# Causal masks of a score stream on another engine, with new orders and a changed feed-forward start

## Chip, cores and metric

The program runs on the 8 NeuronCores of one Trainium2 chip, the same program on each. The metric is the device time of one execution, that of the slowest core, in microseconds (us). Cores 2b and 2b+1 share batch element b. Each holds all its 4096 tokens as keys and 2048 of them as queries: one core has the even 128-token tiles, the other the odd ones. Nothing is exchanged between cores.

## What is computed

A pre-norm layer whose attention (16 heads of 64 + 32 rotary dimensions, keys and values from a latent of 256, causal, with a constant in the denominator) and whose feed-forward part (1024 to 4096 to 1024, piecewise linear Gelu on quantised values) both start from the same normalised x. x is (4, 4096, 1024) in float32.

```python
xn = _layernorm(x, axis=-1)
x = x + attn(xn, ...) + ffn(xn, ...)

# attn
q_c, q_r = heads(x @ Wq), _rope(heads(x @ Wqr))
latent = x @ Wkvd
k_c, v, k_r = heads(latent @ Wku), heads(latent @ Wvu), _rope(x @ Wkr)
scores = jnp.einsum('bhqd,bhkd->bhqk', q, k) * scale
scores = jnp.where(causal[None, None], scores, -jnp.inf)
m = jax.lax.stop_gradient(jnp.max(scores, axis=-1, keepdims=True))
exp_scores = jnp.exp(scores - m)
denom = jnp.sum(exp_scores, axis=-1, keepdims=True)
attn = exp_scores / (denom + C)
y = jnp.einsum('bhqk,bhkd->bhqd', attn, v)
return y @ Wo

# ffn; float2fix rounds to multiples of 1/256
h = float2fix(jnp.einsum('bsd,df->bsf', x, w1) + b1)
h = float2fix(pwlin_gelu_basic(h))      # 32 pieces of width 0.25 on [-4, 4]
out = float2fix(jnp.einsum('bsf,fd->bsd', h, w2) + b2)
```

## The kernel before

All five engines run one program each, in a fixed order, and wait for each other by semaphores. Three parts follow each other.

Front, to about 165 us. SP loads x in 32 tiles of 128 tokens. VectorE takes mean and variance, ScalarE scales ("scale"), TensorE transposes ("tr"), then come the latent ("lat"), rotary keys ("kr"), first queries ("q") and rotary queries ("rope"). GpSimd issues the loads of weights and tables in the order of LOADS; the number beside each is how many x tiles must be scaled before it is issued.

Stream of scores, to about 929 us. For each of 16 heads there are two score computations. The first ("max", L1149 to L1179) has queries in partitions; VectorE reduces slots of 1024 columns to a maximum per query (L1501 to L1507), which is turned ("turn") and cut into three bfloat16 rows by GpSimd ("rows", four dependent instructions), and SP puts these as three more rows under the queries. The second ("st", L1085 to L1099) has keys in partitions. It is cut into 1088 units, 68 for each head: unit U covers one key tile of up to 512 queries, or two on the diagonal, and fills one PSUM bank of three ("passage"). ScalarE turns the bank into weights in bfloat16 (L1374) in one of seven buffers of ET. TensorE multiplies them with the values ("pv", L1223), 65 columns for each 128 queries, and adds up in a bank YB. After the last unit of a block of 512 queries ScalarE copies YB (L1383), VectorE forms the reciprocal of the denominator (L1540, L1558) and GpSimd normalises (L934). Where the query tile of a unit is the key tile itself (even kt on the diagonal), a second matmul adds -1e20 above the diagonal: identity times a triangular table (L1097). The same is done in "max" (L1176).

The order of both streams, of keys, values and queries of later heads, and of all engines in this part is written out when the program is built. The function program_orders goes through queues of work ("streams", "pvs", "rings", "late", ...) and always takes the item that by assumed durations could start first, plus a lead for each queue. Its result is a list for each engine; each engine runs down its own list. GpSimd's holds "rows", "norm" and the casts of the feed-forward weights to bfloat16 (L940).

Feed-forward, from the last head on. w1 is applied in blocks of 128 hidden rows, "hidden(tg, fc)" (8 matmuls, L1242), n = 32 tg + fc, to 512 tokens (tg) at a time. The first ten (HIDDEN) stand in the lists of the last head; VectorE empties the first six banks (L1552). After the stream TensorE does the output projection of attention, "heads_out(n)" (8 matmuls, L1260), of which n = 0 to 5 stand ahead of hidden(10), then one hidden and one projection by turns, then one hidden and one step of the second product, "second" (8 matmuls, L1276). A pair of hidden blocks is unit k:

- ScalarE: empties the banks (L1401, from k = 3), rounds by adding 49152 (L1407), finds the segment by adding another constant (L1417), and evaluates Gelu at both ends of the segment (L1427, twice).
- VectorE: difference (L1596), offset in the segment (L1588), product (L1600), sum (L1603), quantised result into one half of HQ (L1615). Between these stand "residual" (L1625), which empties a projection bank and adds x from a buffer XT, and later "total" (L1638, L1639).

GpSimd issues the loads of x for the residual (XT, L1015), the stores of its result to memory (L1027), loads it again (RL, L1020) and stores the output (L1038), all from buffers of two. SP loads w1 and w2 blocks six deep. A projection n >= 4 waits for residual n - 4, since both use one bank:

```python
            if n >= 4:
                e.wait_ge(s_oev, n - 3)
```

## Time and profile before

| | |
|---|---|
| three runs | 1445.45, 1447.15, 1582.88 us; median 1447.15 |
| the profiled execution | 1441.01 us |
| its span, slowest core (4) | 1439.5 us; the other cores 1432.1 to 1437.5 |
| mean granted TensorE clock | 0.992 to 0.994 of full speed on all cores |
| busy: TensorE matmul | 1365.3 us (95%) |
| busy: VectorE, ScalarE, GpSimd | 1156.2 (80%), 1112.0 (77%), 216.3 us (15%) |
| chain that ended last | TensorE 86%, issue 4%, VectorE 3%, DMA 3%, ScalarE 3% |

Busy time is the time in which at least one instruction of an engine was under way. Matmuls overlap, so the time that one takes is longer than the distance to the next. The chain is followed back from the last instruction, at each step to what released it. Windows and starts are in us from the start of the span.

### The profile page before, as it was taken

Reading aid. Unit: us, or ns where it says so; the run is one execution under the profiler, and the core shown is the slowest. Engines: PE = TensorE matmul, PEld = TensorE weight load, DVE = VectorE, ACT = ScalarE, POOL = GpSimd, SP = SyncE. Lnnn points to the kernel's source line nnn. Section 1 sums busy time; section 2 is a strip of 40 time slices with the busy share of each in tenths; the row PEclk is TensorE's granted clock in tenths of the full one; section 3 lists DMA queues with packets and bytes.
Section 4 is the critical chain, followed back from the end, with each engine's and each line's share of the span. In section 5 each row is a group of like instructions: output and inputs, shape, how many; then the busy total and the mean of one; then the engine's idle time right before and its main releaser. Section 6 shows DMA issues by size and latency. Waiting matters only on the chain.

```text
span 1439.5 us, 36833 instructions; the slowest of 8 cores (1432.1 to 1439.5 us)
## 1 busy us (share of the span) xinstructions
PE 1365.3 (95%) x11200; PEld 767.5 (53%) x11296; DVE 1156.2 (80%) x1373; ACT 1112.0 (77%) x1814; POOL 216.3 (15%) x404
## 2 busy tenths in 40 slices
PE   1899999999999999999999999979999999999996
PEld 1666445565666666666666666534444444444443
DVE  4586757799999999999999996199898888888851
ACT  4687328899899999999999999887777777777700
POOL 4233100111111011111101110022210000000011
PEclk9999999999999999999999999989999999999999
DMA  9864400135254342443202220167867667666674
GB/s 232 216 168 89 81 1 17 28 52 94 43 101 86 58 98 57 78 87 71 58 2 50 65 75 25 24 199 215 241 204 194 191 185 201 185 193 195 168 227 141
DMA packets 85047, 168.91 MB, mean 117 GB/s; under 512 B 29520, under 2 KB 33520, under 8 KB 84080
## 3 DMA queue, kind: packets, MB, share of 16 engines
q1 hardware_dynamic: 66448, 105.61, 26.8%
q0 software_dynamic: 18416, 60.96, 18.6%
q8 instruction: 104, 1.70, 0.5%
q14 instruction: 79, 0.65, 0.2%
HBM read 154.30 MB, written 35.65 MB: 132 GB/s over the span
## 4 chain that ended last, share of the span: by engine, by line
PE 86%; issue 4%; DVE 3%; DMA 3%; ACT 3%; POOL 0%; DVEq 0%; ACTq 0%; POOLq 0%
PE ps L1094 17%; PE ps L1172 17%; PE ps L1276 14%; PE ps L1242 13%; PE ps L1223 10%; PE ps L1081 5%; PE ps L1074 3%; DMA xts<-xt 2%; PE ps L1057 2%; PE ps L1049 2%; PE ps L1260 1%; PE ps L1113 1%; PE ps L1176 1%; PE ps L1097 1%; DVE g L1600 1%
## 5 line engine op out<-in xcount | busy, mean ns | idle before, releaser
L1374 ACT ACTIVATE et<-ps 128x512 bf16<-128x512 f32 x1088 | 580.6, 600 | 40.7 <-PE ps L1094 19.4
L1501 DVE TENSOR_REDUCE mx<-ps 128x1 f32<-128x1024 f32 x448 | 528.1, 1217 | 58.3 <-PE ps L1172 52.0
L1094 PE MATMUL ps<-qh,ka 115*128 115x512 bf16 (+3 forms) x1280 | 385.7, 347 | 1.3 <-issue 0.6
L1172 PE MATMUL ps<-ka,qh 112*128 112x512 bf16 (+1 forms) x1152 | 327.3, 367 | 4.1 <-issue 1.9
L1223 PEld LDWEIGHTS ps<-va,et 128*128 128x128 bf16 x4352 | 211.0, 97 | 107.3 <-issue 17.2
L1223 PE MATMUL ps<-va,et 128*128 128x65 bf16 x4352 | 241.4, 193 | 2.5 <-ACT et L1374 0.4
L1242 PE MATMUL ps<-xnTq,wq_sb 128*128 128x512 bf16 x998 | 241.2, 380 | 1.4
L1094 PEld LDWEIGHTS ps<-qh,ka 115*128 115x128 bf16 x1280 | 120.7, 97 | 79.4 <-issue 8.7
L1242 PEld LDWEIGHTS ps<-xnTq,wq_sb 128*128 128x128 bf16 x1024 | 99.3, 98 | 118.1 <-issue 2.5
L1401 ACT ACTIVATE t<-ps,b1t 128x512 f32<-128x512 f32 x122 | 82.4, 679 | 91.5 <-PE ps L1242 91.5
L1427 ACT ACTIVATE g<-t,biases 128x1024 f32<-128x1024 f32 x128 | 145.5, 1137 | 4.9 <-DVE hq L1615 4.4
L1172 PEld LDWEIGHTS ps<-ka,qh 112*128 112x128 bf16 x1152 | 92.9, 98 | 53.8 <-issue 19.8
L1276 PE MATMUL ps<-hq,w2c 128*128 128x512 bf16 x502 | 119.4, 379 | 0.5
L1276 PE MATMUL ps<-qc,w2c 128*128 128x512 bf16 x501 | 115.1, 379 | 1.3 <-DVE qc L1615 0.8
L934 POOL TENSOR_TENSOR ytok<-ysum,ry 128x256 bf16<-128x256 f32 x64 | 39.4, 616 | 440.4 <-DVE ry L1558 430.1
L1596 DVE TENSOR_TENSOR g<-g 128x1024 f32<-128x1024 f32 x64 | 78.3, 1224 | 31.3 <-ACT g L1427 30.9
L1504 DVE TENSOR_REDUCE mx<-ps 128x4 f32<-128x1024 f32 x64 | 77.6, 1213 | 13.3 <-PE ps L1176 13.0
L1276 PEld LDWEIGHTS ps<-qc,w2c 128*128 128x128 bf16 x512 | 50.0, 98 | 61.4 <-issue 1.2
L1603 DVE SCALAR_TENSOR_TENSOR g<-g 128x1024 f32<-128x1024 f32 x64 | 78.3, 1223 | 5.3 <-DVE g L1600 0.5
L1276 PEld LDWEIGHTS ps<-hq,w2c 128*128 128x128 bf16 x512 | 50.1, 98 | 60.4
L1588 DVE SCALAR_TENSOR_TENSOR t<-t 128x1024 f32<-128x1024 f32 x64 | 78.0, 1218 | 1.8 <-ACT t L1417 1.8
L1377 ACT ACTIVATE qc<-ps 128x512 bf16<-128x512 f32 (+1 forms) x48 | 35.4, 737 | 56.4 <-PE ps L1081 45.6
(116 smaller groups left out, 1503.6 us busy)
## 6 DMA issues: line engine op xcount, KB each, us to landing
wq_sb<-w1bf SPq DMA_DIRECT2D x128, 256.0 KB, 4.0
w2c<-w2bf SPq DMA_DIRECT2D x128, 256.0 KB, 3.7
xtile<-xb SPq DMA_DIRECT2D x24, 512.0 KB, 7.2
w1bf<-w POOLq DMA_DIRECT2D x8, 1024.0 KB, 10.2
w2bf<-w POOLq DMA_DIRECT2D x8, 1024.0 KB, 9.9
xts<-xt POOLq DMA_DIRECT2D x32, 256.0 KB, 5.1
rsd<-os POOLq DMA_DIRECT2D x32, 256.0 KB, 4.0
rl<-rsd POOLq DMA_DIRECT2D x32, 256.0 KB, 5.2
```

The source lines that it names most:

```text
L1094: ins = e.matmul(bank[:, at:at + w], KA[h % 4][0:115, kt * 128:(kt + 1) * 128], QH[h % 3][0:115, q0:q0 + w], start=True, stop=not own)
L1172: ins = e.matmul(bank[:, m:m + wd], QH[hd % 3][0:112, oi * 128:(oi + 1) * 128], KA[hd % 4][0:112, at + m - pos:at + m - pos + wd], start=T ...
L1223: ins = e.matmul(YB[:, t, :], weights(U)[:, c:c + 128], VA[(h // 2) % 2][:, kt, 65 * (h % 2):65 * (h % 2) + 65], start=(kt == 0 and t == 0 ...
L1242: ins = e.matmul(PS[:, 2048 + (n % 4) * 512:2048 + (n % 4) * 512 + 512], W1C[:, n % 6, dc, :], XNQ[:, dc, tg * 512:(tg + 1) * 512], start= ...
L1276: ins = e.matmul(out_bank(n), W2C[:, m % 6, k, :], HQ[tg % 2][:, 8 * g + k, :], start=(g == 0 and k == 0), stop=(g == 3 and k == 7))
L1374: e.activation(weights(U)[:, 0:w], bank[:, 0:w], AF.Exp, scale=SCALE96).then_inc(s_taken, 1)
L1401: e.activation(T1[:, k % 3, 512 * i:512 * i + 512], PS[:, 2048 + (n % 4) * 512:2048 + (n % 4) * 512 + 512], AF.Identity, bias=b1t[:, 2 * f ...
L1427: e.activation(g[:, k % 2, :], T2[:, k % 2, :], AF.Gelu, bias=gb[:, i:i + 1]).then_inc(s_g, 1)
L1501: return e.reduce_max(MX[:, row_of(oi), at:at + 1], bank, axis=AX.X)
L1588: e.scalar_tensor_tensor(a, T2[:, k % 2, :], ROUND - SEG, a, ALU.add, ALU.subtract).then_inc(s_v3, 1)
L1596: e.tensor_tensor(g1, g1, g0, ALU.subtract).then_inc(s_v4, 1)
L1603: e.scalar_tensor_tensor(g0, g1, -4.0, g0, ALU.mult, ALU.add).then_inc(s_v6, 1)
```

## The change

In the score stream the identity matmuls go. Instead GpSimd zeroes the weights above the diagonal after the exponential, in place, with one instruction for each unit that has such a block (one block or two). The product with the values of such a unit waits for this mask and no longer for the exponential. The planner gets a queue of masks for GpSimd, other assumed costs and other leads; the first pair of later keys and values may start earlier in head 0; LOADS has another order.

In the feed-forward part VectorE adds the rounding constant when it empties the first six banks and computes the segments and offsets of units 0 and 1 in the last head. Projections and second product follow the hidden blocks by two blocks more, and no projection beyond the first four stands ahead of hidden(10). XT, RL and OS have four buffers instead of two. The loads of w2 start in the same step as their place behind w1, and the last two stores of the output are issued by SP.

```diff
+def diagonal(unit):
+
+    return [at for kt, at, _ in unit[2] if kt % 2 == 0 and kt // 2 >= 4 * unit[1]]
...
-        begin = 12 if h == 0 else 0
+        begin = 4 if h == 0 else 0
...
-LOADS = ((('idn', 0), 0), (('kvd', 0), 0), (('csk', 0), 0), (('qr', 0), 1),
-         (('ku', 0), 3), (('kr', 0), 4), (('csk', 1), 4), (('cs', 0), 5),
-         (('tile', 0), 5), (('wq', 0), 5), (('far', 0), 6), (('const', 0), 6),
-         (('csk', 2), 8), (('vu', 0), 9), (('cs', 1), 11), (('csk', 3), 12),
-         (('cs', 2), 12), (('csk', 4), 14), (('csk', 5), 15), (('csk', 6), 22),
-         (('cs', 3), 22), (('csk', 7), 24))
+LOADS = ((('idn', 0), 0), (('kvd', 0), 0), (('csk', 0), 0), (('ku', 0), 0),
+         (('qr', 0), 1), (('kr', 0), 4), (('csk', 1), 4), (('cs', 0), 5),
+         (('tile', 0), 5), (('wq', 0), 5), (('const', 0), 7), (('csk', 2), 8),
+         (('vu', 0), 9), (('far', 0), 10), (('cs', 1), 11), (('csk', 3), 12),
+         (('cs', 2), 12), (('csk', 4), 16), (('csk', 5), 18), (('cs', 3), 20),
+         (('csk', 6), 24), (('csk', 7), 26))
...
-            return streamed(*(w for _, _, w in units[q[1]][2])) + 0.056 * sum(
-                kt % 2 == 0 and kt // 2 >= 4 * units[q[1]][1] for kt, _, _ in units[q[1]][2])
+            return streamed(*(w for _, _, w in units[q[1]][2]))
...
-            need.append(("read", ("st", q[1])))
+            need.append(("mask", q[1]) if diagonal(units[q[1]]) else ("read", ("st", q[1])))
...
-        ring_lead = 0.1 if ahead >= 1.55 else 0.06 if scored else 0.3
-        late_lead = -0.5 if due else 0.06 if scored else 0.5
-        for queue, lead in ((tiles, 0.0), (slabs, 0.0), (heads, -0.01), (rings, ring_lead),
+        ring_lead = 0.1 if ahead >= 1.5 else 0.06 if scored else 0.3
+        late_lead = -0.5 if due else 0.06 if scored else 0.55
+        for queue, lead in ((tiles, -0.05), (slabs, 0.0), (heads, -0.01), (rings, ring_lead),
                             (pair0, 0.28), (streams, 0.08),
-                            (ropes, 0.14 if not tiles else 0.12),
-                            (pvs, 0.08), (late, late_lead), (hidden, 0.08)):
+                            (ropes, 0.14 if not tiles else 0.22),
+                            (pvs, 0.08), (late, late_lead), (hidden, 0.13)):
...
+            elif queue is masks:
+                took, key = 0.33 + 0.12 * (len(diagonal(units[q[1]])) - 1), q
...
-        for fc in range(HIDDEN, 32):
-            load_w1(0, fc)
-        e.wait_ge(s_pv, len(UNITS))
-        for tg in range(1, 5):
-            for j in range(32):
-                if tg < 4:
-                    load_w1(tg, j)
-                load_w2(tg - 1, j)
+        for n in range(HIDDEN, 128 + 38):
+            if n < 128:
+                load_w1(n // 32, n % 32)
+            if n == 38:
+                e.wait_ge(s_pv, len(UNITS))
+            if n >= 38:
+                load_w2((n - 38) // 32, (n - 38) % 32)
+        for n in range(30, 32):
+            blk, ft = n // 8, n % 8
+            e.wait_ge(s_oev, 32 + n + 1)
+            e.dma_start(out=outd[ft * 128:(ft + 1) * 128, blk * 512:(blk + 1) * 512],
+                        in_=OS[:, n % 4, :]).then_inc(s_last, 16)
+        e.wait_ge(s_last, 32)
...
+        def mask(U):
+
+            at = diagonal(UNITS[U])
+            e.wait_ge(s_taken, AT_TAKEN["st", U])
+            w = weights(U)
+            if len(at) == 2:
+                block = w.rearrange("p (g c) -> p g c", c=128)[:, at[0] // 128:at[1] // 128 + 1:
+                                                              (at[1] - at[0]) // 128, :]
+            else:
+                block = w[:, at[0]:at[0] + 128]
+            e.affine_select(block, block, [[0, len(at)], [1, 128]], ALU.is_ge, zero, base=0,
+                            channel_multiplier=-1).then_inc(s_msk, 1)
...
-        load_xt(0)
-        load_xt(1)
+        for n in range(4):
+            load_xt(n)
         for n in range(32):
             e.wait_ge(s_oev, n + 1)
-            e.dma_start(out=rsd[n * 128:(n + 1) * 128, :], in_=OS[:, n % 2, :]
-                        ).then_inc(s_rs[n % 2], 16)
-            if n + 2 < 32:
-                load_xt(n + 2)
+            e.dma_start(out=rsd[n * 128:(n + 1) * 128, :], in_=OS[:, n % 4, :]
+                        ).then_inc(s_rs[n % 4], 16)
+            if n + 4 < 32:
+                load_xt(n + 4)
...
-                own = kt % 2 == 0 and kt // 2 >= 4 * qb
                 ins = e.matmul(bank[:, at:at + w], KA[h % 4][0:115, kt * 128:(kt + 1) * 128],
-                               QH[h % 3][0:115, q0:q0 + w], start=True, stop=not own)
-                if own:
-                    ins = e.matmul(bank[:, at:at + 128], idb[:], tri[:, 1, :],
-                                   start=False, stop=True)
+                               QH[h % 3][0:115, q0:q0 + w], start=True, stop=True)
...
-            e.wait_ge(s_taken, AT_TAKEN["st", U])
+            if diagonal(UNITS[U]):
+                e.wait_ge(s_msk, AT_POOL["mask", U])
+            else:
+                e.wait_ge(s_taken, AT_TAKEN["st", U])
...
-        for n in range(4, HIDDEN - 4):
-            heads_out(n)
-        for n in range(HIDDEN, 164):
+        for n in range(HIDDEN, 166):
             if n < 128:
                 hidden(n // 32, n % 32)
-            if n < 36:
-                heads_out(n - 4)
-            else:
-                second((n - 36) // 32, (n - 36) % 32)
+            if n < 38:
+                heads_out(n - 6)
+            else:
+                second((n - 38) // 32, (n - 38) % 32)
...
-            if k < 64:
+            if 3 <= k < 64:
                 rounded(k)
...
-            if k < 64:
+            if 2 <= k < 64:
                 segment(k)
...
-                            b1t[:, n:n + 1], None, ALU.add).then_inc(s_f, 1)
+                            b1t[:, n:n + 1], ROUND, ALU.add, ALU.add).then_inc(s_f, 1)
+            if n in (1, 3):
+                k = n // 2
+                if k == 0:
+                    e.wait_ge(s_pass, AT_PASS["key", 7, 7] + 1)
+                e.wait_ge(s_f, n + 1)
+                e.tensor_scalar(T2[:, k, :], T1[:, k, :], SEG - ROUND, None, ALU.add
+                                ).then_inc(s_seg, 1)
+                offset(k)
...
-            offset(k)
+            if k >= 2:
+                offset(k)
             if k >= 1:
                 interpolate(k - 1, 1)
-            n = 2 * k - 2 if 1 <= k < 4 else 2 * k - 4 if 5 <= k < 18 else None
+            n = {1: 0, 2: 2}.get(k, 2 * k - 4 if 4 <= k < 18 else None)
...
-            if k >= 20 and k % 2 == 0:
-                total((k - 20) // 2)
+            if k >= 21 and k % 2 == 1:
+                total((k - 21) // 2)
```

## Rows read from the trace of the kernel before

**Rows 1.** Busy time by stretch: start:end and length, busy us (instructions), granted clock, DMA share, GB/s.

```profile
core 4: us, PE busy (x) PEld busy (x) DVE busy (x) ACT busy (x) POOL busy (x), PEclk, DMA share, GB/s
0.00:130.00 130.00, 93.04 (x748) 66.24 (x756) 82.96 (x206) 90.61 (x127) 45.31 (x56) 0.99 0.73 186
130.00:300.00 170.00, 164.82 (x1249) 88.98 (x1260) 116.44 (x123) 96.90 (x177) 20.03 (x36) 1.00 0.18 34
300.00:928.00 628.00, 623.30 (x7021) 393.79 (x7048) 551.09 (x627) 578.48 (x1131) 81.47 (x183) 1.00 0.32 64
850.00:928.00 78.00, 77.34 (x847) 46.71 (x852) 41.09 (x55) 69.58 (x137) 7.71 (x16) 1.00 0.10 23
928.00:970.00 42.00, 31.40 (x139) 13.50 (x140) 33.11 (x37) 35.62 (x40) 9.76 (x18) 0.91 0.59 176
```

**Rows 2.** The same view for one head of the stream (68 units).

```profile
627.40:671.50 44.10, 44.04 (x519) 28.75 (x517) 41.09 (x47) 40.82 (x81) 6.27 (x15) 1.00 0.30 59
```

**Rows 3.** Groups by form, TensorE: line, tiles, shapes, count; busy, mean ns; idle before.

```profile
L1097 PE MATMUL ps<-tri_sb,idn_bf 128*128 128x128 bf16 x256 | 49.6, 219 | 0.0
```

**Rows 4.** Instructions in order of time, TensorE: start, us, what, [idle before <-releaser].

```profile
895.44 0.22 PE L1097 MATMUL ps<-tri_sb,idn_bf 128*128 128x128 bf16 x1
895.50 0.22 PE L1094 MATMUL ps<-qh,ka 115*128 115x128 bf16 x1
```

**Rows 5.** Groups by form, GpSimd.

```profile
L934 POOL TENSOR_TENSOR ytok<-ysum,ry 128x256 bf16<-128x256 f32 x64 | 39.4, 616 | 440.4 <-DVE ry L1558 430.1 <-PE ps L1094 5.2 <-DMA qc<-ytok 4.7
...
L949 POOL CAST m<-mr 8x128 bf16<-8x128 f32 x32 | 8.9, 280 | 230.4 <-DVE mr L1521 230.4
```

**Rows 6.** In order of time: exponentials of the stream and the products that follow.

```profile
593.78 0.60 ACT L1374 ACTIVATE et<-ps 128x512 bf16<-128x512 f32 x1
...
594.90 0.19 PE L1223 MATMUL ps<-va,et 128*128 128x65 bf16 x1
...
929.15 0.28 PE L1223 MATMUL ps<-va,et 128*128 128x65 bf16 x4 [0.21 <-ACT et L1374]
```

**Rows 7.** In order of time, TensorE, behind the stream.

```profile
930.54 6.85 PE L1260 MATMUL ps<-qc,wo_sb 128*128 128x512 bf16 x31 [1.11 <-ACT ysum L1383]
941.30 5.30 PE L1260 MATMUL ps<-qc,wo_sb 128*128 128x512 bf16 x16 [3.90 <-DVE os L1625]
...
967.37 3.57 PE L1260 MATMUL ps<-qc,wo_sb 128*128 128x512 bf16 x8 [4.81 <-DVE os L1625]
...
973.35 1.89 PE L1260 MATMUL ps<-qc,wo_sb 128*128 128x512 bf16 x8
...
976.80 1.89 PE L1260 MATMUL ps<-qc,wo_sb 128*128 128x512 bf16 x8
...
1025.94 1.89 PE L1260 MATMUL ps<-qc,wo_sb 128*128 128x512 bf16 x8 [0.63 <-DVE os L1625]
...
1378.47 5.77 PE L1276 MATMUL ps<-qc,w2c 128*128 128x512 bf16 x25 [0.76 <-DVE qc L1615]
```

**Rows 8.** In order of time behind the stream; then issues, 931 to 941 us, KB, us to landing.

```profile
933.73 1.15 ACT L1427 ACTIVATE g<-t,biases 128x1024 f32<-128x1024 f32 x1
...
937.06 1.23 DVE L1596 TENSOR_TENSOR g<-g 128x1024 f32<-128x1024 f32 x1 [3.42 <-ACT g L1427]
938.20 1.22 DVE L1588 SCALAR_TENSOR_TENSOR t<-t 128x1024 f32<-128x1024 f32 x1
...
940.47 0.68 DVE L1625 TENSOR_TENSOR os<-ps,xts 128x512 f32<-128x512 f32 x1
941.07 1.22 DVE L1603 SCALAR_TENSOR_TENSOR g<-g 128x1024 f32<-128x1024 f32 x1
...
933.14 1.15 POOL L1015 DMA_DIRECT2D xts<-xt  x2 [1.79 <-issue]
...
936.80 61.28 SPq L781 DMA_DIRECT2D wq_sb<-w1bf  x19
...
wq_sb<-w1bf SPq DMA_DIRECT2D x6, 256.0 KB, 5.0
xts<-xt POOLq DMA_DIRECT2D x2, 256.0 KB, 5.4
```

More of the change, by code:

```diff
@@ L343, in program_orders @@
     scored = 0
-    while left or reads or slots or copies or adds or invs or rows or norms or sp_rows or sp_queries or sp_keys or sp_sums or pool_after \
+    while left or reads or slots or copies or adds or invs or rows or norms or masks or sp_rows or sp_queries or sp_keys or sp_sums or pool_after \
             or sp_first or firsts:
@@ L460, in program_orders @@
                 order["act"].append(("read", q))
+                if q[0] == "st" and diagonal(units[q[1]]):
+                    masks.append(("mask", q[1]))
                 order["taken"].append(q)
```

107 lines of the change are left out of this document (57 added, 50 removed).

## Prediction

> **What bounds the kernel now.** I read the table of cores first: all eight lie within 7 us of each other, so one can stand for all; the rows are core 4's, the slowest. Next the table of stretches [rows 1]. From 300 to 928 us, the stream of scores, TensorE is busy 623.3 of 628 us: whatever leaves TensorE there leaves the time, as long as no other engine comes too late. One head of that stream lasts 44.1 us, in which VectorE works 41.1 and ScalarE 40.8 [rows 2]: both have 7% of room. Before 130 us TensorE lacks 37 us of work (it waits for loads and transposes), from 130 to 300 us another 5.2. From 928 to 970 us, where the stream ends and the feed-forward part begins, it is busy only 31.4 of 42 us and the granted clock is 0.91. The view of waits says for whom: the "os" writes of VectorE (L1625). So there are two places where something can be won: TensorE's work in the stream, and the hole behind it.
>
> **The identity matmuls of the score stream.** The change takes out 256 of them [rows 3]. Their 219 ns are latency, not price. The price is the distance from one start to the next, 895.44 to 895.50 [rows 4]; where several follow each other it is 0.055 to 0.06 us, and I take 0.0575. 256 x 0.0575 = 14.7 us leave TensorE, all of it where TensorE is the bound: a head should fall from 44.1 to 43.2 us.
>
> **The masks on GpSimd.** They are 192 instructions: three units of each head and block of queries; 128 have one block of 128 columns, 64 have two. No such instruction is in the trace. The nearest rows are the two-input product of 256 columns, 616 ns, and the cast of 128 columns, 280 ns [rows 5]. A mask reads one operand, so I take 0.35 us for one block and 0.55 for two, and 0.2 us for the hop to GpSimd (ScalarE to TensorE shows 0.21 us of waiting in the last line of [rows 6]). That is 128 x 0.35 + 64 x 0.55 = 80 us on an engine that works 216 us of the span. What counts is whether a mask delays the product with the values. TensorE starts the product of unit U some four units behind its scores, and a unit lasts 44.1 / 68 = 0.65 us. Read off unit by unit, the time from the end of an exponential to its product is 1.67 us in the median of the 192; a short one is 593.78 + 0.60 = 594.38 to 594.90, 0.52 us [rows 6], and the last of the 192 has the last line there, with nothing between. A masked unit needs 0.35 + 0.2 + 0.15 = 0.7 us (0.9 for two blocks). In the old order 27 of the 192 would miss that, by 11 us in sum; an order that puts each product after its mask fills most of these with other work. A mask also stands in GpSimd's queue behind "rows" (four dependent instructions, 32 times, [rows 5]), behind loads, and behind normalisations, which wait for VectorE 430 us in all; a product behind such a mask waits, and all of TensorE behind it. I count -2 us (0 to -9). In the last units of the stream TensorE waits 0.21 us for every exponential; three of the last five are masked, and the last one's 0.55 us and a hop lie on the path: -0.7 us.
>
> **The hole after the stream.** A step of eight matmuls takes TensorE 1.727 us (973.35 to 976.80 are two). From the end of the first four projections, 937.4, to 976.80 us it does 15 steps, 25.9 us, in 39.4: 13.5 us are lost, 3.9 before 941.30, 4.8 before 967.37, most of the rest at half clock after these pauses (eight matmuls took 3.57 us, the 16 from 941.30 took 1.7 us too long) [rows 7]. The chain behind: ScalarE does rounding, segment and the table load and begins Gelu at 933.73; so VectorE interpolates only from 937.06 and comes to the first residual at 940.47, and projections 4 and later wait for it [rows 8]. After the change the rounding of units 0 to 2 and the segments of 0 and 1 are VectorE's, done before the end of the stream: four instructions more, two of them of 1.22 us, while it works 41 of 78 us (850 to 928 us, [rows 1]); hidden, and if not they cost at most these 4 us once. The table load then follows the copy of the sums: Gelu at 931.2, both halves by 933.5, interpolation until 935.8 (1.14 us a step). The residual is next, but its xt tile is issued at 933.14 and takes 5.4 us: 938.6. TensorE's order is now hidden(10), then projection 4. The weights of hidden(10) are issued at 936.80 and take 5.0 us: TensorE waits until 941.8, 0.5 us later than today, and then again at a lowered clock (1.7 us). So the first pause stays. The second goes, since there are two hidden blocks more ahead of each projection: a unit takes VectorE 4 x 1.14 + 3 x 0.60 = 6.4 us with residuals and 5.2 without, residual(4) comes out at 957.1 where TensorE asks for it at 959.0, residual(8) at 969.8 against 972.9. Losses 4.4 + 1.7 = 6.1 us against 13.5: +7.4 us (3 if a second pause returns, 11 if the first weights land sooner).
>
> **The rest of the feed-forward.** From 1025 to 1036 us TensorE waits three times for a residual, 0.63 (in [rows 7]), 1.30 and 0.99 us, because VectorE waits for xt tiles in two buffers. With four, a tile is asked for 8 steps = 13.8 us ahead, against 5.4 us to land: +2.9. The 0.76 us before 1378.47 [rows 7] is a wait for the last hidden units; the second product is now two steps later: +0.8. New waits are possible: VectorE may write over quantised blocks only when the product with them is done, which now comes two steps later too; four banks and its own lead cover it, 0 (to -1). Loads of the second weights in another order: TensorE never waited for them, 0. The two last stores are issued by SP and not by GpSimd, whose issue is 0.57 us [rows 8]: 0 (to +0.5).
>
> **The lists and loads of the front.** "ku" is fetched ahead of the rotary weights, "far" and "const" later, transposes are preferred. All of it happens while the DMA engines are full (0.73 of the first 130 us [rows 1]), and the bytes stay the same: what comes earlier pushes something else back. To be won are the 5.2 us of idle from 130 to 300 us and a few of the 37 before; as much can be lost. 0 (-5 to +5).
>
> **Sum.** 14.7 - 2 - 0.7 + 7.4 + 2.9 + 0.8 = 23.1 us. The profiled execution took 1441.0 us (its span is 1439.5, 1.5 lie around it) and would take 1417.9. It was 6.1 us under the median of the runs, 1447.15; on their scale the forecast is 1424.0 us, 1.6% less. About 2%, 29 us, is what a measurement of this kernel can tell from no change.
>
> **Rivals.** (a) More than that: the lists give 4 us and the first pause shrinks by 4, 23.1 + 8 = 31 us, 1416. For it: 42 us of idle before 300 us. Against: loads that nothing shortens.
> (b) The masks are seen. The room of ScalarE and VectorE falls from 7 to 5% of a head, products wait for masks stuck behind rows and normalisations, and most of the 14.7 us come back; the hole gives 3: 14.7 - 9 - 0.7 + 3 + 2.9 + 0.8 - 3 = 8.7 us, 1438. For it: a fixed order and the covers of half a microsecond. Against: the median cover of 1.67 us.
> (c) Slower than before: a mask is dear on GpSimd. At four times the 2.4 ns per column of the product in [rows 5] it takes 1.3 us for one block and 2.5 for two. In each of 64 groups the three exponentials end about 1.3 us apart, the masks at 1.5, 4.0 and 5.3 after the first, the products are due at 1.7, 3.0 and 4.3: each group is late by 1.0 us, 1.2 with the hop back. 64 x 1.2 = 77 us, and 1424 + 77 - 2 = 1499. It decides from about 1.0 us for one block, where 0.4 us per group (64 x 0.4 = 26) eats the gain. Against it: no GpSimd product of the trace costs more than some 2.5 ns a column of 128 partitions. The Trainium skill, "GPSIMD Engine Reference", gives in its section on elementwise cycle accounting about 12 cycles an element for loops with data-dependent branches, which would be an estimate of 10 ns a column, and its section on engine selection sends elementwise work to VectorE; by that this rival would come true, and no row here shows such a loop.
>
> **Chances.** Forecast (gain 14 to 29) 0.58, (a) 0.20, (b) 0.16, (c) 0.04, a small loss by the lists 0.02. The range takes in the forecast, (a) and (b): from 14.7 + 11 + 2.9 + 0.8 + 0.5 + 5 = 34.9 us less to 14.7 - 9 - 1 + 3 + 2.9 + 0.8 - 1 - 5 = 5.4 us less, 1412 to 1442. Faster by over 2%: (a) and the edge of the forecast, 0.23. Slower by over 2%: (c) and a little, 0.05. The rest, 0.72, is within 2%.
>
> **What would show it.** A head of 43.2 us in the stream; masks of 0.3 to 0.4 and 0.5 to 0.6 us; under 3 us of TensorE waits on them; one pause of 4 to 5 us after the stream that ends on the weights of hidden(10), none of that size behind it, none of a residual thereafter; first exponential of head 1 within 5 us of today's. Wrong would make it: masks of 1 us, a head that stays at 44, a second pause, or a front that moves by more.

## The result and the profile after

The changed kernel takes 1419.56 us (median of five runs) against 1447.15 us; set against the runs of the kernel before in the same session the ratio is 0.983 [0.981, 0.985]. Some runs, here and below, have one die at a lower clock and take longer; they are in the medians, and the ratios leave them out. The profiled execution took 1418.98 us, where the prediction had 1417.9 for it; its span is 1417.4 (core 3; all cores 1408.1 to 1417.4). So the two profiled executions differ by 22.0 us, for 23.1 forecast. The sum came out; two of its terms did not, and that their errors cancel is luck, as the table shows.

**Where the time came from.** Each row is the time between two events on one core; medians over the eight cores, us. The last column shares the prediction's terms out by rows: its 14.7 - 2 us of the stream by the heads.

| from, to | before | after | won | the prediction |
|---|---|---|---|---|
| start, first exponential of head 0 | 165.9 | 167.9 | -2.0 | 0 |
| head 0 | 103.5 | 101.4 | +2.1 | about 1 |
| heads 1 to 13 | 574.2 | 566.0 | +8.2 | about 10 |
| heads 14 and 15, to the last exponential | 81.3 | 82.8 | -1.5 | about 1 |
| last exponential, first projection | 1.9 | 2.4 | -0.5 | -0.7 |
| first projection, last matmul | 496.5 | 487.2 | +9.3 | 7.4 + 2.9 + 0.8 |
| last matmul, end | 10.7 | 4.4 | +6.3 | 0 |

The rows add up to 21.9 us. The cores differ by some 4 us in the long rows (484.8 to 489.4 in the last but one, after).

The stretches of the changed kernel, with the columns of [rows 1]; then one head of it, 446.8 to 490.2 us, as in [rows 2]:

```profile
core 3: us, PE busy (x) PEld busy (x) DVE busy (x) ACT busy (x) POOL busy (x), PEclk, DMA share, GB/s
0.00:130.00 130.00, 91.26 (x750) 64.44 (x751) 83.24 (x206) 90.12 (x125) 45.23 (x56) 1.00 0.75 185
130.00:300.00 170.00, 165.28 (x1256) 88.54 (x1255) 116.45 (x125) 98.80 (x182) 26.91 (x57) 1.00 0.18 34
300.00:920.00 620.00, 613.76 (x6793) 378.21 (x6789) 557.62 (x630) 576.60 (x1126) 137.61 (x351) 1.00 0.33 64
920.00:962.00 42.00, 35.87 (x169) 15.51 (x166) 31.46 (x36) 32.81 (x39) 12.39 (x24) 0.92 0.64 196
...
446.80:490.20 43.40, 43.36 (x505) 27.78 (x504) 41.17 (x47) 41.12 (x82) 10.16 (x26) 1.00 0.34 59
```

The head is 0.7 us shorter than the one of [rows 2], and TensorE is as full as before; ScalarE and VectorE keep 2.2 us of room. Most heads of this core take 43.2 to 43.7 us (43.9 to 44.2 before), but head 1 takes 46.5 and head 7 45.2 (45.0 and 44.1 before). The masks, by form (busy us, mean ns | idle before), and the view of what waits for them:

```profile
L970 POOL TENSOR_SCALAR_AFFINE_SELECT et<-et 128x128 bf16<-128x128 bf16 x128 | 38.1, 298 | 346.7 <-ACT et L1405 345.2 <-POOL m L982 0.8 <-POOL ytok L949 0.4
L970 POOL TENSOR_SCALAR_AFFINE_SELECT et<-et 128x256 bf16<-128x256 bf16 x64 | 26.5, 415 | 61.8 <-ACT et L1405 61.1 <-POOL ytok L949 0.6
...
L970 POOL TENSOR_SCALAR_AFFINE_SELECT et<-et x192: 286/292/1077, 169.5 to 922.0; 128x128 bf16<-128x128 bf16 x128, 128x256 bf16<-128x256 bf16 x64
...
PE ps L1256 <- POOL et L970: 1.4, 3, 0.5
```

A mask is 298 ns for one block and 415 for two; TensorE waited for a mask three times, 1.4 us in all, two of them at the end of the stream. The Trainium skill, "GPSIMD Engine Reference", section on elementwise cycle accounting, has about 12 cycles an element for data-dependent branching, an estimate of 1.3 us for a block; the rows of this instruction, at 298 ns, do not show such a cost.

Behind the stream (TensorE on core 3, start, us, what, [idle before <-releaser]), against [rows 7]:

```profile
921.61 0.41 PE L1256 MATMUL ps<-va,et 128*128 128x65 bf16 x8 [0.46 <-POOL et L970]
922.47 0.28 PE L1256 MATMUL ps<-va,et 128*128 128x65 bf16 x4 [0.46 <-POOL et L970]
923.65 7.89 PE L1293 MATMUL ps<-qc,wo_sb 128*128 128x512 bf16 x28 [0.89 <-ACT ysum L1414]
932.62 1.02 PE L1293 MATMUL ps<-qc,wo_sb 128*128 128x512 bf16 x4 [1.08 <-DMA qc<-ytok]
936.83 3.12 PE L1275 MATMUL ps<-xnTq,wq_sb 128*128 128x512 bf16 x8 [3.19 <-DMA wq_sb<-w1bf]
939.75 2.38 PE L1293 MATMUL ps<-qc,wo_sb 128*128 128x512 bf16 x8
941.97 1.89 PE L1275 MATMUL ps<-xnTq,wq_sb 128*128 128x512 bf16 x8
```

One pause of 3.19 us on the weights of hidden(10), a new one of 1.08 on the turned sums, then no pause at all; the waits for residuals in [rows 7] are gone. Counting steps of 1.727 us as in the prediction, the eight steps from 923.65 to 945.42 us lose 7.95 us, against 13.5 before: 4.3 are the two pauses, 3.7 slow matmuls (the first 28 take 7.89 us where 31 took 6.85 before, the eight of hidden(10) 3.12 for 1.89). The granted clock is 0.81 from 924 to 932 us and 0.66 from 937 to 942. The waits of TensorE from there to the end, before (core 4, from 976 us) and after (core 3, from 946): source, us in total, times, longest.

```profile
PE ps L1260 <- DVE os L1625: 2.9, 3, 1.3
PE ps L1276 <- DVE qc L1615: 0.8, 1, 0.8
```

```profile
PE ps L1309 <- DMA w2c<-w2bf: 0.9, 2, 0.8
```

The waits of 2.9 and 0.8 us went as the prediction said; the second product pays 0.9 us to the w2 loads, which now start six hidden blocks later. So 5.5 + 2.9 + 0.8 - 0.9 = 8.3 of the 9.3 us of this row are read off; 1.0 is within what the cores differ.

**The end.** Last instructions of the kernel before (core 4): the last store on GpSimd, then the drain that closes the engine's program (duration in ns, start):

```profile
1431.14 0.54 POOL L1038 DMA_DIRECT2D out<-os  x1 [6.36 <-DVE os L1639]
...
L1664 POOLq DRAIN  x1: 5617/5617/5617, 1433.6 to 1433.6; - x1
L1664 SPq DRAIN  x1: 129/129/129, 1418.8 to 1418.8; - x1
```

and of the changed one (core 3):

```profile
1414.23 0.69 DVE L1680 SCALAR_TENSOR_TENSOR os<-ot,rl 128x512 f32<-128x512 f32 x1
...
L1706 POOLq DRAIN  x1: 5944/5944/5944, 1405.2 to 1405.2; - x1
L1706 SPq DRAIN  x1: 7/7/7, 1417.2 to 1417.2; - x1
```

GpSimd waits for its last transfer before it closes, and closing takes it 5.6 us in one kernel and 5.9 in the other. With the last two stores on SP it closes while TensorE still works, and SP's own drain takes 7 ns. The prediction compared only the costs of issue.

### The profile page after: what moved, and what is told of

Same layout as the page of the kernel before. It is cut to its first block, busy times and chain, and to the rows that moved or that the text cites. A ratio compares the mean times of both kernels' runs of the same rounds, so it can differ in the third digit from the quotient of the medians.

```text
span 1417.4 us, 36905 instructions; the slowest of 8 cores (1408.1 to 1417.4 us)
## 1 busy us (share of the span) xinstructions
PE 1356.3 (96%) x11040; PEld 750.3 (53%) x11040; DVE 1159.3 (82%) x1375; ACT 1107.0 (78%) x1809; POOL 279.1 (20%) x594
## 4 chain that ended last, share of the span: by engine, by line
PE 89%; DMA 4%; ACT 3%; issue 2%; DVE 1%; POOL 0%; ACTq 0%; DVEq 0%; SPq 0%; POOLq 0%
PE ps L1202 17%; PE ps L1127 17%; PE ps L1275 16%; PE ps L1309 15%; PE ps L1256 10%; PE ps L1115 5%; PE ps L1293 3%; DMA qc<-wqr 2%; PE ps L1108 2%; PE ps L1091 2%; PE ps L1083 2%; PE ps L1206 1%; ACT xnt L1347 1%; DMA w2c<-w2bf 1%; ACT et L1405 1%
## 5 line engine op out<-in xcount | busy, mean ns | idle before, releaser
L1256 PE MATMUL ps<-va,et 128*128 128x65 bf16 x4352 | 244.6, 193 | 5.3 <-issue 2.2
L1275 PE MATMUL ps<-xnTq,wq_sb 128*128 128x512 bf16 x1024 | 244.8, 381 | 3.5 <-DMA wq_sb<-w1bf 3.2
L1127 PEld LDWEIGHTS ps<-qh,ka 115*128 115x128 bf16 x1280 | 116.3, 97 | 95.5 <-issue 18.8
L970 POOL TENSOR_SCALAR_AFFINE_SELECT et<-et 128x128 bf16<-128x128 bf16 (+1 forms) x192 | 63.9, 337 | 408.4 <-ACT et L1405 406.3
L1072 POOL DMA_DIRECT2D out<-os x30 | 16.3, 544 | 324.3 <-DVE os L1680 323.9
```

The lines of the kernel that those rows point to most:

```text
L1127: ins = e.matmul(bank[:, at:at + w], KA[h % 4][0:115, kt * 128:(kt + 1) * 128], QH[h % 3][0:115, q0:q0 + w], start=True, stop=True)
L1256: ins = e.matmul(YB[:, t, :], weights(U)[:, c:c + 128], VA[(h // 2) % 2][:, kt, 65 * (h % 2):65 * (h % 2) + 65], start=(kt == 0 and t == 0 ...
L1275: ins = e.matmul(PS[:, 2048 + (n % 4) * 512:2048 + (n % 4) * 512 + 512], W1C[:, n % 6, dc, :], XNQ[:, dc, tg * 512:(tg + 1) * 512], start= ...
```

## Experiments

Kernels are compared by the ratio to the kernel before, measured beside it, and by the rows of the table above. The change has 0.983 [0.981, 0.985].

**The end: e1 and e2.** The changed kernel with its last two stores given back to GpSimd, and the kernel before with only that edit.

```diff
-        for n in range(30, 32):          # SP's program
-            e.wait_ge(s_oev, 32 + n + 1)
-            e.dma_start(out=outd[...], in_=OS[:, n % 4, :]).then_inc(s_last, 16)
...
-        for n in range(30):              # GpSimd's program
+        for n in range(32):
```

> The changed kernel with all 32 output stores issued by GpSimd again. Theory: what the change gained at the end is GpSimd's drain of 5.6 to 5.9 us, which can only begin after its last store has landed and which the changed kernel has behind it by then. So from the last matmul to the end it should be 10.5 to 11 us again instead of 4.4, and the whole 6 us longer than the changed kernel. Rival (what I put down before the result): SP only answers faster and issues faster; then it is 0.5 us longer.

> The kernel before with one edit: the last two output stores are issued by SP. Theory of the drain: the stretch from the last matmul to the end falls from 10.7 to about 4.5 us, and the kernel is 6 us faster, nothing else moves. Rival: SP is only faster to issue, 0.5 us.

e1: 0.9876 [0.9853, 0.9899], last matmul to end 11.3 us for 4.4. e2: 0.9961 [0.9944, 0.9978], 4.3 us for 10.7, the other rows within 1.5 us of before. The row is worth 6.9 us in one kernel and 6.4 in the other: shown from both sides, and the rival of 0.5 us fell. GpSimd's drain is 6.1 us in e1 and ends with the kernel; in e2 it is 5.5 us and over before TensorE is done.

**Masks alone: e3.** The kernel before with the masks and what belongs to them in the planner (their queue, need and cost, no cost for the identity matmul), all leads as before.

```diff
+        if masks:
+            offer("pool", masks, [("read", ("st", masks[0][1]))], -0.1)
...
-            need.append(("read", ("st", q[1])))
+            need.append(("mask", q[1]) if diagonal(units[q[1]]) else ("read", ("st", q[1])))
```

> The kernel before with the masks alone: GpSimd zeroes the weights, no identity matmuls in the score stream, the planner gets the queue of masks; all leads, the loads of the front, the feed-forward part and its tail as before. Theory: the stream of 16 heads shortens by 14.7 us less the time in which a product waits for its mask; the changed kernel shows 8.6 us from the first to the last exponential, heads 1 to 13 shorter by 0.63 us each. If the masks are the cause of all of it, this kernel gives 8 to 12 us there and nothing elsewhere. Rival: part of the 8.6 us comes from the new leads and the new begin in head 0 (2.1 us of it lie in head 0); then it is 5 to 7 us here.

1.0061 [1.0030, 1.0092]: longer by 0.6%, where theory (8 to 12 us won) and rival (5 to 7) both had a gain. TensorE is spared the same matmuls as in the change, and heads 1 to 13 take 579.6 us, 5.4 more than before. On core 3, 270 to 845 us, TensorE waits now for masks and for the staging of the keys of a later head:

```profile
PE ps L1122 <- ACT kstage L1405: 4.1, 2, 3.7
PE ps L1251 <- POOL et L965: 3.8, 13, 0.3
```

**The gap behind the stream: e4, e5, e16.** w1 blocks 10 to 15 issued ahead of the turned sums (e4); the first xt loads held back until the turned sums have landed (e5); both (e16).

```diff
+        for fc in range(HIDDEN, HIDDEN + 6):   # e4, e16: SP, ahead of the turns
+            load_w1(0, fc)
...
+        e.wait_ge(s_ytr, 128)                  # e5, e16: GpSimd, ahead of load_xt
```

> The changed kernel, but SP issues the weights of hidden blocks 10 to 15 ahead of the last transposition of attention's result, while the stream still runs (their buffers are free by then). Theory: the first pause behind the stream is TensorE's wait for the weights of hidden(10), 3.2 us, which are issued only when that transposition has landed, and the lowered clock behind it (about 2 us). With early weights the pause of 3.2 us is gone, of the one before it (1.1 us, waiting for the transposition) all or more is left: 3 to 5 us faster than the changed kernel. Rival: hidden(10) is held by something else next, the emptied bank or the residual for projection 4; the xt tiles land at 933 us, so projection 4 would wait until about 933.5 and the gain is 2 us or less.

> The changed kernel, but GpSimd issues the first four xt tiles only when the last transposition of attention's result has landed. In the changed kernel this transposition needs 8.8 us from its issue until the weights of hidden(10) are issued behind it, in the kernel before 5.4 us. Theory: the four xt tiles (1 MB), issued 1.7 us after it instead of two tiles, take DMA time from it; alone it lands 3 us earlier, and hidden(10) starts 3 us earlier; the first residual comes later (xt tiles land near 936), which projection 4 only asks for at about 935. In sum 1 to 3 us faster than the changed kernel. Rival: the transposition is slow for another reason, the pause stays, and the late xt tiles cost up to 3 us.

> The changed kernel with two edits together: the w1 blocks 10 to 15 are issued before the turned sums, and the first loads of x for the residual wait until the turned sums have landed. Each alone left the time where it was (0.9846 and 0.9837 of the kernel before, the change 0.9831): the first moved the pause from hidden(10) to hidden(12). Theory: VectorE's and ScalarE's chain (table load, Gelu, interpolation) is the second limit of this gap, so the pause only moves again: 1417 to 1422. Rival: the two hinder each other in the DMA queues, and together they save the pause and the half clock behind it, 4 to 6 us: 1413 to 1416.

e4 0.9846 [0.9811, 0.9881], e5 0.9837 [0.9813, 0.9861], e16 0.9839 [0.9817, 0.9861]: none differs from the change. So the gain of 3 to 5 us in e4 and of 1 to 3 us in e5 did not come, and the rival of e4 (2 us or less) held. In e4 first projection to hidden(10) falls from 11.8 to 7.7 us and the next six hidden blocks rise from 22.4 to 25.2; TensorE on core 1 of e4:

```profile
935.23 1.89 PE L1295 MATMUL ps<-qc,wo_sb 128*128 128x512 bf16 x8
939.17 3.51 PE L1277 MATMUL ps<-xnTq,wq_sb 128*128 128x512 bf16 x8 [2.05 <-ACT t L1434]
```

The pause moves to hidden(12), whose bank ScalarE has not emptied, and brings the half clock along (granted clock 0.57 from 939 to 943 us). With both edits it is 7.7 and 26.5. The second limit of this gap is the chain of ScalarE and VectorE, as the theory of e16 said.

In e5 half of the theory holds. From the issue of the last transposition to that of the w1 loads behind it pass 5.4 us on all eight cores; in the change these are 5.4 us on four cores and 7.7 to 8.8 on the other four. But on core 3 the weights then take 6.0 us from issue until TensorE goes on, for 3.3 in the change, and the pause is 5.47 us for 3.19: what the xt loads no longer cost the transposition they cost the weights.

**Which lead do the masks need: e6 to e8.** Old kernel plus masks plus slack 0.1 of the products and lead 0.13 of the hidden blocks (e6); old kernel plus masks plus the new leads of ScalarE's reads and VectorE's slots (e7); old kernel plus all new lists and loads, with identity matmuls (e8).

```diff
-  0.0 if scored < 80 else 0 if queue is pvs else ...      (hidden, 0.08)
+  0.0 if scored < 80 else 0.1 if queue is pvs else ...    (hidden, 0.13)     # e6
-  offer("act", reads, ..., 0.07)    offer("dve", slots, need, 0.02)
+  offer("act", reads, ..., 0.05)    offer("dve", slots, need, 0.07)          # e7
```

> The kernel before with masks alone (as in the run before) and two planner numbers of the change: a product with the values is planned at least 0.1 us after what it needs is ready, from unit 80 on (0 before), and the lead of the hidden blocks is 0.13. With masks alone heads 1 to 13 took 579.6 us, 5.4 more than before and 13.6 more than in the changed kernel, and TensorE's gaps ahead of the products grew from 0.7 to 14 us in heads 2 to 13. Theory: the lists placed products with no reserve for the extra hop, and this slack is what mends it: heads 1 to 13 in 566 to 570 us. Rival: the mending edit is that of the leads of ScalarE and VectorE (next run); then 577 to 580 us here.

> The kernel before with masks alone and two other planner numbers of the change: lead of ScalarE's reads 0.05 instead of 0.07, of VectorE's slots 0.07 instead of 0.02. Theory (slack of the products mends the lists): heads 1 to 13 stay at 577 to 580 us. Rival: 566 to 570 us.

> The kernel before with every edit to planner numbers, to the order of loads and to the begin in head 0, but with identity matmuls and no masks. Theory: the new numbers only repair what the masks need; without masks heads 1 to 13 take what they took before, 574 us, or a little more by the slack, up to 578. Rival: the new lists are better by themselves and gave the 8 us of the changed kernel's stream; then 566 to 570 us. Head 0 and the start tell of the front: in the changed kernel the first exponential came 2.0 us later and head 0 was 2.1 us shorter; expected here the same.

e6 1.0057 [1.0036, 1.0077], e7 1.0116 [1.0061, 1.0172], e8 1.0063 [1.0040, 1.0085]; heads 1 to 13: 577.5, 581.1, 580.0 us. Neither masks with one of these leads nor the lists without masks win anything. The theory of e6 fell, its rival's range holds the 577.5; e7 is 1 us above the 577 to 580 of its theory; e8 misses the 574 to 578 us of its theory and still more the 566 to 570 of its rival.

**Taken out of the change one by one: e9 to e11, e14.** Old leads of reads and slots (e9), slack 0 (e10), old LOADS and start of later keys (e11), and the ring threshold, how many heads the maximum stream may be ahead (counted in ring items and units) before it gets its larger lead (e14):

```diff
-        ring_lead = 0.1 if ahead >= 1.5 else 0.06 if scored else 0.3
+        ring_lead = 0.1 if ahead >= 1.55 else 0.06 if scored else 0.3
```

> The changed kernel with the old leads of the two reading queues (ScalarE's reads 0.07 for 0.05, VectorE's slots 0.02 for 0.07); masks and all else stay. The time from the first exponential of head 1 to that of head 14 was 574.2 us before and 566.0 after; with masks alone it was 579.6, with masks and the new values of these two leads 581.1, with masks and the slack of the products 577.5, with all lists and no masks 580.0. Theory: no single lead carries the gain, the order is a fit of the masks with all of them; undone alone, this one gives back 3 to 6 us (569 to 572; 1422 to 1426). Rival A: this one carries it: 577 to 582, 1431 to 1436. Rival B: it has no part in it: 566, 1419.5.

> The changed kernel with the slack of the products with the values back at 0 (0.1 in the change). Theory (the gain is a fit of masks and lists): this slack lets a product stand behind other work until its mask is done, so of all single edits it should matter most: TensorE waits ahead of the products rise from 0.7 us to 5 to 14 in a core's stream, heads 1 to 13 take 570 to 576 us against 566.0, in all 1424 to 1430. Rival A: the slack alone did not mend the waits in the old lists, so it has no part here either: 566, 1419.5. Rival B: everything hangs on it: 580, 1434.

> The changed kernel with the old order of LOADS and the old start of the first pair of later keys and values (12 units into head 0 for 4). My prediction priced these at 0. Theory: the front alone moves: first exponential within 2 us of 167.9, head 0 up to 2 us longer, heads 1 to 13 at 566 to 568, in all 1419 to 1423. Rival: the late start leaves keys and values of later heads behind for the whole stream (that is where the lists without masks lost 5.8 us), and heads 1 to 13 go to 572 to 580, in all 1426 to 1434.

> The changed kernel with the threshold of the ring queue back at 1.55. Theory: it carries what the slack does not; heads 1 to 13 go from 566.0 to 572 to 580 us, in all 1425 to 1434. Rival: no part in it: 566, 1419.5, and then the loss in the old kernel with masks comes from what is left, the leads of rotary queries, tiles and late items.

| | ratio | first exponential | heads 1 to 13 |
|---|---|---|---|
| the change | 0.983 [0.981, 0.985] | 167.9 | 566.0 |
| e9 | 0.9835 [0.9808, 0.9861] | 168.4 | 565.3 |
| e10 | 0.9899 [0.9880, 0.9917] | 168.5 | 570.1 |
| e11 | 0.9859 [0.9843, 0.9874] | 174.0 | 566.4 |
| e14 | 0.9907 [0.9887, 0.9926] | 168.1 | 577.3 |

The leads of e9 have no part: its theory (3 to 6 us given back) fell, its rival B held. e10 costs 4.1 us in the heads, the low edge of its theory, but not in the theory's way: TensorE waits for a mask at most once (0.3 us) on any core there, not 5 to 14 us ahead of products; what appears are waits for staged keys and their transfer (5.2 us on core 0, 3.9 on core 3). Why the slack keeps these away is open. e11's theory held for the heads and missed the front: the first exponential comes 6.1 us later, head 0 is 0.9 shorter; the new order of loads (or the early start of keys, not told apart) repairs what the other new leads cost the front. e14 alone undoes the whole gain of the heads, as its theory said. On core 3, 270 to 845 us, TensorE then waits for

```profile
PE ps L1127 <- ACT kstage L1408: 4.4, 5, 1.7
PE ps L1256 <- POOL et L970: 3.5, 12, 0.3
```

where the change has neither; e3 has the same two. The twelve mask waits are there on all eight cores, the staging waits on six. On this core heads 1 to 13 are 11.3 us longer than in the change. By the distance from one matmul's start to the next, beyond what is usual for its shape, the mask waits cost 5.5 us of that and the staging waits 5.2. The change in turn has 3.7 us of other waits there that e14 hardly has, and e14 small gaps that the view leaves out, so this is no full account.

The twelve mask waits have one place, the seam of two heads. In e14 (core 3, head 4 to head 5) the exponential of the last unit of a head, then GpSimd, then TensorE's product:

```profile
450.27 0.65 ACT L1405 ACTIVATE et<-ps 128x512 bf16<-128x512 f32 x1
...
450.07 0.41 POOL L970 TENSOR_SCALAR_AFFINE_SELECT et<-et 128x256 bf16<-128x256 bf16 x1 [0.68 <-ACT et L1405]
450.73 0.28 POOL L979 CAST m<-mr 8x128 bf16<-8x128 f32 x1 [0.25 <-POOL et L970]
...
452.13 0.42 POOL L982 TENSOR_TENSOR m<-mr,m 8x128 bf16<-8x128 f32 x1
452.75 0.54 POOL L970 TENSOR_SCALAR_AFFINE_SELECT et<-et 128x128 bf16<-128x128 bf16 x2 [0.20 <-ACT et L1405]
...
453.18 0.28 PE L1256 MATMUL ps<-va,et 128*128 128x65 bf16 x4 [0.30 <-POOL et L970]
```

and GpSimd at the same seam in the change:

```profile
446.42 0.29 POOL L970 TENSOR_SCALAR_AFFINE_SELECT et<-et 128x128 bf16<-128x128 bf16 x1 [0.57 <-ACT et L1405]
447.45 0.28 POOL L979 CAST m<-mr 8x128 bf16<-8x128 f32 x1 [0.74 <-DVE mr L1553]
```

In e14 the four "rows" instructions stand in GpSimd's list ahead of the last mask of the head, so this mask, whose exponential was done at 450.9 us, runs only from 452.75, and its product waits. In the change the mask goes first. The lists have it so in every head: with threshold 1.55 (e3, e6, e7, e14) "rows" stands ahead of that mask, with 1.5 (the change, e13, e20) behind it. The product of that unit comes three scores behind its own at all twelve seams in e14, and five at eleven of them in the change. So the threshold decides whether a mask stands behind "rows".

**The corners: e13, e19, e20.** Old kernel with masks, slack, hidden lead 0.13 and threshold 1.5 (e13); with threshold and hidden lead but no masks (e19); with masks, threshold and hidden lead but no slack (e20).

> The kernel before with masks, slack 0.1 of the products, the lead 0.13 of the last head's hidden blocks, and the threshold of the ring queue (how far the maximum stream may run ahead before it gets its larger lead) at 1.5 for 1.55. Without the threshold it took 1453.3 us, heads 1 to 13 577.5 (574.2 before, 566.0 in the changed kernel). Theory: slack and threshold together are what the masks need, and the order comes out as the changed kernel's: heads 1 to 13 at 566 to 570, in all 1440 to 1445 (the tail and the gap behind the stream are the old ones). Rival: the threshold is worth little alone, the gain needs the start of the later keys and values or the other leads too: 575 to 580, 1451 to 1456.

> The kernel before with the threshold of the ring queue at 1.5 for 1.55 and the lead of the last head's hidden blocks at 0.13 for 0.08; no masks. Theory: the threshold keeps the maximum stream from running so far ahead that products and scores wait, whatever does the masking; without masks the order was already free of such waits (0.9 us ahead of products), so it gives nothing: heads 1 to 13 at 572 to 577 us, 1441 to 1449 in all. Rival A: half of the change's gain in the stream is the threshold's: 566 to 570, 1436 to 1440. Rival B: it takes masks to be of use and harms without them, as all new lists without masks did (580): 578 to 582, 1448 to 1453.

> The kernel before with masks, the ring threshold 1.5 and the hidden lead 0.13; no slack, all other leads as before. Masks alone took 1453.8 us and heads 1 to 13 579.6; masks with slack, hidden lead and threshold 1435.6 and 566.4. In the changed kernel the slack was worth 4.1 us in these heads. Theory: the two add up, so 570 to 572 and 1438 to 1442 in all. Rival A: the threshold alone does it, 566 to 568, 1434 to 1437. Rival B: either alone does nothing, 577 to 580, 1450 to 1454.

e13 0.9936 [0.9913, 0.9958], e19 1.0070 [1.0043, 1.0097], e20 0.9974 [0.9935, 1.0012]; the last includes 1, so for e20 the heads tell. e13 has its theory's 566 to 570 us in the heads. Heads 1 to 13, us:

| | threshold 1.55 | threshold 1.5 |
|---|---|---|
| identity matmuls | 574.2 (before) | 582.0 (e19) |
| masks | 579.6 (e3) | 566.1 (e20) |
| masks and slack | 577.5 (e6) | 566.4 (e13) |

(e19, e20, e13 and e6 have the hidden lead 0.13.) The same two edits with the hidden lead left at 0.08 (e17 without masks, e18 with them) gave no time: in their lists the first hidden block stands ahead of the last "turn" of head 15, and the engines come to wait for each other for good. Up to there, in heads 1 to 13, TensorE's lists are those of e19 and e20, so the hidden lead has no part in this table.

Masks cost 5.4 us with one threshold and win 15.9 with the other; the threshold costs 7.8 us without masks and wins 13.5 with them. So the theory of e19 fell, its rival B held; in e20 the heads are those of rival A, the whole (median 1439.05 us) lies in the theory's range. The 4 us of the slack in e10 do not appear in heads 1 to 13 here (e20 against e13), though the whole is 3.5 us longer without the slack (1439.05 and 1435.58). Why 1.5 suits the masks is shown for the mask waits, by the order of "rows" and mask; what makes the staging waits, and what the threshold costs without masks, is open.

**The price of a mask: e12 and e15.** Each mask done four times (e12) or twice (e15) in place, lists unchanged, the output the same.

```diff
+            for again in range(3):              # e15: range(1), and no factor 3 below
+                e.affine_select(block, block, ...).then_inc(s_rep, 1)
+                e.wait_ge(s_rep, 3 * (AT_POOL["mask", U] - 1) + again + 1)
             e.affine_select(block, block, ...).then_inc(s_msk, 1)
```

> The changed kernel with each mask done four times in place (GpSimd waits for each before the next); the lists stay, computed for one. The output is the same. A mask then takes about 4 x 0.29 = 1.2 us for one block and 4 x 0.42 = 1.7 for two, which is close to what rival (c) of the prediction assumed (1.3 and 2.5). Rival (c)'s working: it decides from about 1.0 us, each of 64 groups late by some 0.5 to 0.9 us, so 30 to 60 us more than the changed kernel: 1450 to 1480. Theory, with the slack of the changed lists and a median cover of 1.67 us: only a mask that ends later than its product is due costs; half of the 192 are within 1.67 us and would miss by 0.3 us on average, so 20 to 35 us more, 1440 to 1455. If masks are never on the path: 1420. The waits of TensorE for a mask, 1.4 us in all now, should account for the difference.

> The changed kernel with each mask done twice in place; same output, lists unchanged. One block then takes about 0.62 us from start to end, two blocks 0.87. Theory (the new lists put a product as soon as its mask of 0.33 or 0.45 us is done by the planner's figures, so that any longer mask is seen, and each wait slows the matmuls after it): the cost grows nearly in proportion, a third of the 149 us of four masks: 35 to 60 us more, 1455 to 1480. Rival (the prediction's threshold): below 1.0 us a mask is covered: 0 to 15 more, 1420 to 1435.

With the waits between the repeats a mask is longer than both expectations had it. From its first start to its last end it takes 0.71 us for one block and 0.94 for two in e15, 1.56 and 2.01 in e12 (medians, core 3; 0.29 and 0.41 in the change).

e15: 1433.0 us, 0.9924 [0.9895, 0.9953], heads 1 to 13 at 577.1: 13.4 us more than the change. e12: 1.085 [1.075, 1.094], 1567.6 us (two runs): 148 more, heads 1 to 13 at 672.4. The waits of TensorE for masks, e15 on core 2, then e12 on core 3:

```profile
PE ps L1261 <- POOL et L975: 7.7, 18, 0.9
```

```profile
PE ps L1261 <- POOL et L975: 86.9, 77, 2.5
```

and what such a wait does to the matmuls behind it in e12:

```profile
502.39 0.59 PE L1207 MATMUL ps<-ka,qh 112*128 112x512 bf16 x2
...
505.62 0.28 PE L1261 MATMUL ps<-va,et 128*128 128x65 bf16 x4 [2.08 <-POOL et L975]
...
507.13 0.38 PE L1261 MATMUL ps<-va,et 128*128 128x65 bf16 x4 [0.65 <-POOL et L975]
507.32 0.62 PE L1132 MATMUL ps<-qh,ka 115*128 115x512 bf16 x1
507.73 1.06 PE L1207 MATMUL ps<-ka,qh 112*128 112x512 bf16 x2
```

Two matmuls of 512 columns take 1.06 us there and 0.59 before the pauses; the granted clock is 0.50 from 507.5 to 510.2 us, the lower level (1.2 GHz), and the core's mean falls from 0.997 to 0.969. Core 3 is 137.5 us longer than in the change and waits 85.5 us longer for masks: in e12 a late mask costs its wait and about 0.6 of it again. Rival (c) had the right mechanism and too small a price. It assumed 5.1 us of masks in a group of three; e12 has 5.1, and costs not 77 but 148 us. And it does not begin at 1.0 us: at 0.71 us a block the cost is already 13.4 us, nearly the 14.7 of the identity matmuls. All expectations for e12 fell. For e15 the theory of a proportional cost (35 to 60 us) fell; 13.4 us lies in the rival's range (0 to 15), but the masks are not covered, as the 7.7 us of waits show. Both runs keep the lists planned for short masks; what lists planned for long ones would give was not tried.

## Where the prediction was wrong, and what held

Two steps failed. The order of the stream was counted at nothing, and it cost 5.7 us; the engine of the last two stores was priced by its issue alone, at 0, and it gave 6.3 us. The total comes out because these two cancel. The ratio forecast, 0.984, lies in the interval; the time forecast, 1424.0 us, is 4.4 us too long, as it stands on a median of 1447.15 where the kernel before took 1444.1 to 1446.5 (medians) beside the experiments. By the prediction's own steps:

- **Identity matmuls, 14.7 us.** The price of one is right: in heads 1 to 13 of the kernel before (core 3) the next matmul starts 0.058 us behind such a one (median). 208 of the 256 fall in heads 1 to 13, 12.0 us. That all of it becomes time is not shown: with the best orders found heads 1 to 13 give 8 to 9 us (e9, e13, e20), and with others they lose (e3). Not the removal alone decides but its fit with the lists.
- **Masks.** 0.30 and 0.42 us for assumed 0.35 and 0.55; 1.4 us of waits in all, of which 0.9 at the end of the stream, for assumed 2 in the stream and 0.7 at its end. The sizes were near, and a mask stuck behind "rows", which rival (b) named, is what e14 shows.
- **The lists of the stream, counted at nothing: wrong.** The stream with the front gave 6.3 us where 14.7 - 2 - 0.7 = 12.0 stood. On core 3 heads 1 to 13 are 4.5 us shorter, though 12.0 us of matmuls are gone: the rest went into gaps of the new order. Heads 14 and 15 take 1.5 us more, and masks alone give 1.3 of such a loss (e3, 82.6 us). A threshold moved by 0.05 is worth 8 to 14 us of either sign in these lists; the range had ±5 for the front and, in the stream, only what masks might cost.
- **The two last stores, 0 (to +0.5): wrong.** +6.3 us, by GpSimd's drain of 5.6 us, which stood in the trace before; e1 and e2 settle it.
- **The hole, 7.4 us: 5.5 came** (13.5 to 7.95 us lost). The mechanism is right: a pause on the weights of hidden(10), none on residuals. It was put at 4.4 us and is 3.2, but the turned sums came 1.1 us late, and slow matmuls cost 3.7 us where 1.7 stood. The issue of w1 waited for the turned sums: on this core 8.8 us after the transposition was issued, on four other cores 5.4, as in the core shown before.
- **xt buffers 2.9, last hidden units 0.8.** Both waits went. That the loads of the second weights cost nothing missed by 0.9 us.
- **The front, 0.** -2.0 and +2.1. The zero hides two effects of several us (e11).

Of what "would show it", the masks of two blocks (0.42 us for 0.5 to 0.6) and the pause (3.2 for 4 to 5) came out shorter, the second pause of 1.1 us was not foreseen, and a head took 43.4 us for 43.2.

## What to carry to other kernels

When a planner writes the order, an edit of the work and the planner's constants are one change: test each with the other, since either alone may lose. Look in every engine's list at what stands ahead of a short item that others wait for. A cover must be counted with all that a wait brings, the lowered clock behind it too: here 0.4 us more per mask cost 13 us. Look at the last 10 us of the trace: an engine that is slow to close should not own the last transfer.

## What the runs showed of the hardware

GpSimd's closing drain lasts 5.6 and 5.9 us after its last work in the two kernels (5.5 and 6.1 in e2 and e1), SP's 7 to 129 ns (rows above). And a mask beside VectorE can take three times as long. In the change, core 3, in the last head:

```profile
888.92 0.69 DVE L1600 TENSOR_SCALAR t<-t 128x1024 f32<-128x1024 f32 x1
889.05 0.83 POOL L970 TENSOR_SCALAR_AFFINE_SELECT et<-et 128x256 bf16<-128x256 bf16 x1 [1.23 <-ACT et L1405]
889.73 1.23 DVE L1579 SCALAR_TENSOR_TENSOR t<-t 128x1024 f32<-128x1024 f32 x1
890.03 1.08 POOL L970 TENSOR_SCALAR_AFFINE_SELECT et<-et 128x128 bf16<-128x128 bf16 x1 [0.15 <-ACT et L1405]
```

0.83 us for 0.41, and 1.08 for 0.29, each ending 0.15 to 0.3 us behind VectorE's instruction. The Trainium skill, "SBUF — State Buffer", section "SBUF: two separate sides", says that the two engines share a port pair which one instruction holds to its end, among others one of VectorE with two SBUF inputs. The trace agrees in that neither mask ends before VectorE's instruction does. In the stream VectorE mostly reduces from PSUM, and the masks stay at 0.29 and 0.41.
